# Adding sparse corrections in DRAM for two of four token tiles, and spreading them on the chip for the other two

## The diff under test

For tiles 0 and 1 nothing is spread. SyncE stores their uncorrected rows as soon as `base_ready` says so. A fourth column of `gath` holds the partition's number, so the matmul that picks each token's scale now picks the number of its slice too; VectorE adds the token's row times 64 and gets `index`. GpSimd then issues two indirect DMAs, each of 128 rows of 16 float32, that add `u` to the output in DRAM, seen as rows of 16 columns. They wait for the two stores, the index and `u`. For tile 2 VectorE spreads as before; for tile 3 ScalarE spreads 8 of the 16 columns and VectorE the other 8. VectorE adds both.

```diff
+        pos = sb("pos", [P, 2])
+        index = sb("index", [P, 2], mybir.dt.uint32)
...
-        wide = [vflat[:, D:2 * D], late[:, 2, 0:D], late[:, 2, D:2 * D], late[:, 3, 0:D]]
+        wide = {NT - 2: late[:, 2, 0:D], NT - 1: late[:, 3, 0:D]}
...
-            for i, hf in ((0, 0), (0, 1), (2, 0), (1, 0), (2, 1), (3, 0), (1, 1), (3, 1)):
-                sp.wait_ge(tile_done[i], hf + 1)
-                cols = slice(hf * HALF, (hf + 1) * HALF)
-                sp.dma_start(out[i * P:(i + 1) * P, cols], xres[:, i, cols]).then_inc(stored, 16)
-            sp.wait_ge(stored, 16 * 2 * NT)
+            for i in range(2):
+                sp.wait_ge(base_ready, i + 1)
+                sp.dma_start(out[i * P:(i + 1) * P, :], xres[:, i, :]).then_inc(rows_stored, 16)
+            for i in range(2, NT):
+                for hf in range(2):
+                    sp.wait_ge(tile_done[i], hf + 1)
+                    sp.dma_start(out[i * P:(i + 1) * P, hf * HALF:(hf + 1) * HALF],
+                                 xres[:, i, hf * HALF:(hf + 1) * HALF]).then_inc(stored, 16)
+            sp.wait_ge(rows_stored, 32)
+            sp.wait_ge(stored, 16 * 4)
+            sp.wait_ge(scattered, 32)
...
+            nc.gpsimd.iota(pos[:], [[P * TILES, 2]], base=0, channel_multiplier=TILES,
+                           allow_small_or_imprecise_dtypes=True)
+            nc.gpsimd.iota(gath[:, 3:4], [[0, 1]], base=0, channel_multiplier=1, allow_small_or_imprecise_dtypes=True)
...
+            pool.wait_ge(rows_stored, 32)
+            pool.wait_ge(index_ready, 1)
+            pool.wait_ge(delta_ready, 1)
+            slices = out.rearrange("n (t j) -> (n t) j", j=SLICE)
             for i in range(2):
-                pool.wait_ge(wide_ready, i + 1)
-                for hf in range(2):
-                    r = xres[:, i, hf * HALF:(hf + 1) * HALF]
-                    nc.gpsimd.tensor_tensor(r, r, wide[i][:, hf * HALF:(hf + 1) * HALF],
-                                            ALU.add).then_inc(tile_done[i], 1)
-                    pool.wait_ge(tile_done[i], hf + 1)
+                nc.gpsimd.indirect_dma_start(slices, bass.IndirectOffsetOnAxis(index[:, i:i + 1], 0),
+                                             ubuf[:, 0, i, :], None, compute_op=ALU.add).then_inc(scattered, 16)
...
-                for j in range(SLICE):
+                for j in range(SLICE // 2):
...
-            chain.link(V.tensor_copy(got[:, :, 0:3], psum[:, 4, 0:4 * NT].rearrange("p (i n) -> p i n", n=4)[:, :, 0:3]))
+            chain.link(V.tensor_copy(got[:], psum[:, 4, 0:4 * NT].rearrange("p (i n) -> p i n", n=4)))
+            dve.wait_ge(consts_ready, 2)
+            V.tensor_tensor(index[:], got[:, 0:2, 3], pos[:], ALU.add).then_inc(index_ready, 1)
...
-            for i in range(NT - 1):
-                t3 = [P, TILES, SLICE]
-                V.tensor_tensor(wide[i].rearrange("p (t j) -> p t j", t=TILES),
-                                onehot[:, i, :].bitcast(F32).unsqueeze(2).to_broadcast(t3),
-                                u[:, i, :].unsqueeze(1).to_broadcast(t3), ALU.mult).then_inc(wide_ready, 1)
+            def spread_columns(i, lo, hi):
+
+                V.tensor_tensor(wide[i].rearrange("p (t j) -> p t j", t=TILES)[:, :, lo:hi],
+                                onehot[:, i, :].bitcast(F32).unsqueeze(2).to_broadcast([P, TILES, hi - lo]),
+                                u[:, i, lo:hi].unsqueeze(1).to_broadcast([P, TILES, hi - lo]),
+                                ALU.mult).then_inc(wide_ready, 1)
+
+            spread_columns(NT - 2, 0, SLICE)
+            spread_columns(NT - 1, SLICE // 2, SLICE)
             for i in (NT - 2, NT - 1):
+                dve.wait_ge(wide_ready, i - 1)
                 if i == NT - 1:
                     dve.wait_ge(wide_last, 1)
-                else:
-                    dve.wait_ge(wide_ready, NT - 1)
...
-                nc.tensor.matmul(psum[:, 4, 4 * i:4 * i + 3], ohT[:, i, :].bitcast(F32), gath[:, 0:3], start=True,
+                nc.tensor.matmul(psum[:, 4, 4 * i:4 * i + 4], ohT[:, i, :].bitcast(F32), gath[:], start=True,
```

More of the change, by code:

```diff
@@ L248, in program @@
         delta_ready, wide_ready, wide_last = sem("delta_ready"), sem("wide_ready"), sem("wide_last")
+        index_ready, rows_stored, scattered = sem("index_ready"), sem("rows_stored"), sem("scattered")
         gath_ready, rows_picked, picked = sem("gath_ready"), sem("rows_picked"), sem("picked")
```

## What the kernel has to compute

```python
tok_dims = DIMS[tile_idx]                 # the 16 columns of the token's slice
x_slice = jnp.take_along_axis(xf, tok_dims, axis=1)
...
delta = (b + s * x_local) * output_scale[tile_idx][:, None]
out = jnp.zeros_like(xf).at[jnp.arange(N)[:, None], tok_dims].set(delta)
return x + out.reshape(B, S, D)
```

## Baseline

| | before |
|---|---|
| time, median of 3 runs | 1260.89 us (1260.58 to 1261.55) |
| time of the profiled execution | 1261.58 us |
| its span | 1259.8 us |
| TensorE (PE) busy | 1204.4 us, 96% of the span |
| VectorE (DVE) busy | 786.0 us, 62% |
| ScalarE (ACT) busy | 494.2 us, 39% |
| GpSimd (POOL) busy | 102.5 us, 8% |
| chain that ended last | PE 88%, DVE 8%, the rest 1% or less each |

### Profiler output for the unedited kernel

The page is one execution under the profiler, slowest core; times in us unless marked ns, Lnnn a source line. Parts: engine busy times, 40 slices in busy tenths (PEclk is TensorE's granted clock), DMA queues, the critical chain, the costliest instruction groups (busy, mean ns, idle before and its releaser), DMA issues.

```text
span 1259.8 us, 14767 instructions
## 1 busy us (share of the span) xinstructions
PE 1204.4 (96%) x5874; PEld 1003.4 (80%) x5874; DVE 786.0 (62%) x1068; ACT 494.2 (39%) x718; POOL 102.5 (8%) x149
## 2 busy tenths in 40 slices
PE   6999999999999999999999999999999999999961
PEld 4888888878888888888888888888788887799950
DVE  5332358875756757747657567534455348779997
ACT  4331334453432533444335324412232235666631
POOL 3000000000000000000000000000010113225432
PEclk9999999999999999999999999999999999999985
DMA  5222022242142131330421412241313110000001
GB/s 204 77 94 98 1 102 79 87 137 97 36 165 100 67 134 67 126 109 34 167 101 36 165 68 100 101 167 74 110 67 134 67 36 31 34 1 1 2 2 67
DMA packets 16581, 105.43 MB, mean 84 GB/s; under 512 B 2176, under 2 KB 2304, under 8 KB 4736
## 3 DMA queue, kind: packets, MB, share of 16 engines
q1 hardware_dynamic: 16512, 104.48, 23.0%
HBM read 102.38 MB, written 2.10 MB: 83 GB/s over the span
## 4 chain that ended last, share of the span: by engine, by line
PE 88%; DVE 8%; ACT 1%; issue 1%; POOL 1%; DMA 0%; DVEq 0%; POOLq 0%; ACTq 0%
PE psum L1626 53%; PE psum L1770 23%; PE psum L2016 3%; PE psum L1723 2%; PE psum L2000 2%; PE psum L1967 1%; DVE hmax L1402 1%; PE psum L1636 1%; PE psum L1977 1%; PE psum L1980 1%; PE psum L1972 1%; PE psum L1927 0%; PE psum L1661 0%; DVE xs L1502 0%; DVE stat L891 0%
## 5 line engine op out<-in xcount | busy, mean ns | idle before, releaser
L1626 PE MATMUL psum<-slot,xT 128*128 128x512 f32 x1776 | 450.4, 391 | 0.9 <-issue 0.9
L1626 PEld LDWEIGHTS psum<-slot,xT 128*128 128x128 f32 x1776 | 332.5, 188 | 69.4 <-issue 1.3
L1626 PE MATMUL psum<-xT,slot 128*128 128x512 f32 x744 | 172.3, 391 | 0.6 <-POOL slot L497 0.6
L1770 PE MATMUL psum<-slot,qT 128*128 128x512 f32 x680 | 163.7, 392 | 2.3 <-DVE slot L1061 1.3
L1626 PEld LDWEIGHTS psum<-xT,slot 128*128 128x128 f32 x744 | 138.9, 188 | 30.0 <-POOL slot L497 1.0
L1770 PEld LDWEIGHTS psum<-slot,qT 128*128 128x128 f32 x680 | 126.5, 188 | 28.9 <-issue 3.3
L1770 PE MATMUL psum<-slot,qs 128*128 128x512 f32 x504 | 118.4, 389 | 0.0
L652 ACT CAST slot<-slot_raw 128x2048 fp32r<-128x2048 f32 x39 | 74.8, 1918 | 100.1 <-PE psum L1626 55.9
L1770 PEld LDWEIGHTS psum<-slot,qs 128*128 128x128 f32 x504 | 94.6, 188 | 19.6
L1626 PE MATMUL psum<-xslot,xT 128*128 128x512 f32 x240 | 93.5, 389 | 0.0
L1061 DVE TENSOR_TENSOR slot<-slot_raw,slot 128x2048 fp32r<-128x2048 f32 x39 | 89.0, 2287 | 4.8 <-ACT slot L652 3.6
(11 more groups left out here) (235 smaller groups left out, 1457.8 us busy)
## 6 DMA issues: line engine op xcount, KB each, us to landing
slot_raw<-in_keys_dram SPq DMA_DIRECT2D x25, 1024.0 KB, 4.7
slot_raw<-in_values_dram SPq DMA_DIRECT2D x17, 1024.0 KB, 4.7
xslot_raw<-in_values_dram SPq DMA_DIRECT2D x15, 1024.0 KB, 4.8
xslot_raw<-in_keys_dram SPq DMA_DIRECT2D x7, 1024.0 KB, 4.8
xres<-in_x_dram SPq DMA_DIRECT2D x8, 512.0 KB, 4.5
raw<-in_wq_dram SPq DMA_DIRECT2D x4, 1024.0 KB, 6.4
raw<-in_wk_dram SPq DMA_DIRECT2D x4, 1024.0 KB, 4.7
raw<-in_wv_dram SPq DMA_DIRECT2D x4, 1024.0 KB, 4.8
```

What stands on the lines that cost most here:

```text
L1626: ins = nc.tensor.matmul(dst, st(a), mov(c), start=first and n == 0, stop=last and n == 2, skip_group_check=shared)
L1770: ins = nc.tensor.matmul(psum[:, bank0 + m, :], q_part(f, a, c, m), half_rows(k_buf(g, (K_LO if b else K_HI)[f]), c), start=first and b == ...
```

## A guess before measuring

VectorE was taken to bound the stretch after `u`; its path saves about 5.2 us, less 0.5 us for the indirect DMAs, so 1260.89 - 4.7 = 1256.2 us, range 1254.3 to 1260.0 us.

## On the chip

Change in run time: -0.45%.

| | before | after |
|---|---|---|
| time, median | 1261.18 us (4 runs, 1260.58 to 1261.55) | 1255.14 us (4 runs, 1253.31 to 1255.42) |
| ratio of the times | | 0.9955, 95% interval 0.9943 to 0.9967 |
| time of the profiled execution | 1261.58 us | 1255.42 us |
| its span | 1259.8 us | 1253.5 us |
| `u` ready (start of its last operation + 0.22) | 1246.34 us | 1245.73 us |

The kernel became 6.0 us faster, 0.45%.

What follows compares the result with a forecast made beforehand.

Steps and rivals of the forecast that it cites:

- Its mechanism: Behind `u`, VectorE sets the end; without GpSimd's adds beside it, it ends near 1251.1 instead of 1256.55 us.
- its saving of 4.7 us: Behind `u`: about 5.2 us saved on VectorE's path, less 0.5 us for the indirect DMAs.
- VectorE's work behind `u`: After `u`: one full spread 1.23, half a spread about 0.65, four adds about 2.8; 4.75 us with gaps.
- the last store lands as before: End of the span: still 3.25 us behind VectorE's last add, mostly the last store, 2.1 us of it landing.
- The index and the wider copy: Ahead of `u`: the index add and wider copy cost VectorE at most 0.2 us.
- hidden or end slightly last: Behind `u`: two indirect DMAs, startable at 1246.4 us, hidden if landed by about 1254 us; 0.5 us taken off.
- The estimate of 1 to 3 us: GpSimd behind `u`: making each indirect DMA's set of 128 descriptors takes 1 to 3 us, with no row behind it.
- the 2.1 us for landing: End of the indirect DMAs: landing assumed to take as long as the last store's, 2.1 us.
- The strongest way to a slower kernel: Behind `u`: indirect writes take over 5 us each on GpSimd, one after the other; time near 1263 us.

Runs made afterwards that it cites:

- only the indirect DMAs: Changed kernel with spreads and adds of tiles 2 and 3 left out, their rows stored uncorrected when their base is ready; 1254.62 us, ratio 0.9952.

## Review

### Why the prediction was right

The main cause of the measured 6.0 us is that GpSimd no longer adds beside VectorE. Before, VectorE set the end, and its operations were stretched by GpSimd's adds: four adds took 5.57 us where they take 2.50 us with GpSimd idle. Leaving out GpSimd's four adds alone, with all of VectorE's work kept, shortened the tail, the stretch from `u` to the end of the span, from 13.46 to 8.74 us. That is 4.72 us, where the whole change brought 5.69 us, and the kernel took 1256.62 us. Of the 4.72 us, 4.14 are VectorE's earlier end; 0.58 us lie behind its last add, where the stores of tiles 0 and 1 no longer stand in the last queue. The tails with either part taken away, and with both:

| tail, us | GpSimd adds tiles 0 and 1 | GpSimd does nothing |
|---|---|---|
| VectorE spreads tiles 0, 1, 2 | 13.46 (kernel before) | 8.74 |
| VectorE spreads tile 2 | 10.96 | |
| VectorE spreads tile 2 and half of 3 | | 7.06 |
| the same, and the indirect DMAs | | 7.77 (kernel after) |

GpSimd's adds are worth 4.7 us taken away first and 3.9 us taken away last (10.96 to 7.06), the spreads 2.5 us first and 1.7 us last (8.74 to 7.06). The row of 7.06 us also holds the half spread of tile 3, which VectorE took over from ScalarE: about 0.5 us, since its adds begin 1.75 us after the first spread's start there and 1.26 us after it with one spread. Without this cost both together would have brought 6.9 us instead of 6.4, so the single gains, 4.7 and 2.5 us, overlap by only about 0.3 us. GpSimd's adds are the larger part in either order.

The prediction was 1256.2 us with a range of 1254.3 to 1260.0 us, and 1255.14 us was measured. Its mechanism held; its saving of 4.7 us was too small against 5.69 us in the tail. Step by step:

- VectorE's work behind `u` would shrink from 10.2 to 4.75 us, because its adds would again take the time of an add with GpSimd idle. Right, a little too long: it took 4.27 us. Four adds in a row took 2.49 us, not 2.8, since each begins nearly 0.1 us before the one ahead of it ends, and the one and a half spreads about 1.75 us, not 1.9.
- The end would still come 3.25 us behind VectorE's last add, "the last store lands as before". This term was mis-sized: it was 2.78 us with the indirect DMAs left out. The last store no longer stands behind stores of tiles 0 and 1; before, its issue ended 0.72 us after the add, and with the stores of those tiles moved ahead 0.36 us after it. That is 0.36 of the 0.47 us, a gain of its own that the sum lacked; the rest lies behind the issue and stays unexplained.
- The index and the wider copy would cost up to 0.2 us ahead of `u`. They cost nothing that can be seen: from the start of the last reduction into `gath` to the end of `u` it took 9.28 us before (1237.06 to 1246.34) and 9.29 us after (1236.44 to 1245.73). The 0.16 us of the index add overlap the next operation, which starts 0.08 us later.
- The indirect DMAs, for which no price had been measured, would be hidden or end slightly last, and 0.5 us were taken off. Right in kind: they set the end and add 0.71 us. That the 0.5 us came so near is in part luck, as it was a guess. The estimate of 1 to 3 us for each on GpSimd held with 1.98 and 1.87 us, and the 2.1 us for landing with 2.2 us from the end of GpSimd's share (1250.83 to 1253.06). They did not start at once, as the prediction had it: the first began 0.94 us behind `u`. And the last store beside them landed 2.6 us after its issue instead of 2.3 us.
- The strongest way to a slower kernel needed over 5 us on GpSimd for each indirect DMA. From the start of the first to the end of the second it was 4.16 us for both.

Together these make the 1.0 us by which the saving was forecast too small (4.7 against 5.69 us): 0.5 us from the first point, 0.5 us from the second and 0.2 us from the third, less 0.2 us from the fourth. The medians differ by 6.04 us and the tails by 5.69 us. That rest is well inside the interval of the ratio, which runs from 4.2 to 7.2 us in time, and no part of the change was seen to cause it.

### What to carry to other kernels

Before you move work between VectorE and GpSimd, look whether they run two-input operations on SBUF side by side: a pair of 128x512 adds took 1.67 us here where VectorE's alone takes 0.68 us, so on a path that VectorE sets GpSimd's help took more than it gave: without GpSimd's four adds VectorE ended 4.14 us earlier, and by the 2.50 us of its own four it could have made them itself in about 2.5 us. This is an estimate; a kernel with all eight adds on VectorE was not run. When data is mostly ready early and a sparse part comes late, store the ready part early and let an indirect adding DMA bring the rest; two such DMAs, each of 128 rows of 64 bytes, cost 6.4 us from their data to the end of the span with nothing beside them and 7.8 us beside other work, so they pay only where the path that they relieve is at least that long. And count the stores in the last queue, not only the last one.

### What the runs showed that was not expected

The time in front of the change differs by up to 3.3 us between the profiled executions, and nearly all of it arises in one group of 16 matmuls at 20 us, the first of the first projection, in which the kernels do not differ. Its row (start us, us) in the kernel with VectorE's two spreads left out, and in the one with the indirect DMAs left out:

```profile
19.82 3.93 PE L1661 MATMUL psum<-xT,slot 128*128 128x512 f32 x16 [0.70 <-ACT xT L574]
```

```profile
20.31 6.81 PE L1673 MATMUL psum<-xT,slot 128*128 128x512 f32 x16 [0.68 <-ACT xT L581]
```

| profiled kernel | the 16 matmuls, us | `u` ready, us |
|---|---|---|
| VectorE's two spreads left out | 3.93 | 1243.74 |
| after the change | 5.60 | 1245.73 |
| GpSimd's adds left out | 5.99 | 1246.06 |
| before the change | 6.11 | 1246.34 |
| only the indirect DMAs | 6.16 | 1246.44 |
| indirect DMAs left out | 6.81 | 1247.04 |

The order of the two columns is the same. So the length of this early group moves the end by up to about 3 us, half of what this change is worth, and 0.51 of the 0.61 us in front of the tail between the two kernels of this study lie in it (6.11 against 5.60 us).

The windows of one microsecond show the granted clock. With the two spreads left out (window, us, PE busy, PEclk, DMA share, GB/s):

```profile
17.00:18.00 1.00, 0.87 (x4) 1.00 0.00 0
...
22.00:23.00 1.00, 1.00 (x6) 1.00 0.76 320
```

With the indirect DMAs left out:

```profile
17.00:18.00 1.00, 0.34 (x2) 0.50 0.00 0
...
22.00:23.00 1.00, 1.00 (x3) 0.50 0.86 360
...
25.00:26.00 1.00, 1.00 (x3) 0.50 0.56 66
26.00:27.00 1.00, 1.00 (x5) 0.74 0.80 336
```

In the kernel before:

```profile
17.00:18.00 1.00, 0.87 (x5) 1.00 0.00 0
...
22.00:23.00 1.00, 1.00 (x3) 1.00 0.84 352
```

In the first TensorE kept the clock of 1.00 (2.4 GHz) and the window at 22 us counts six matmuls; in the second it had 0.50 (1.2 GHz) from 17 us until it rose between 26 and 27 us, and that window counts three. By these two alone the clock would be the cause. The kernel before does not fit: its windows from 17 to 28 us all show 1.00, and yet that window counts only three matmuls here too, and the 16 took 6.11 us. With GpSimd's adds left out and with only the indirect DMAs behind `u` it is the same, 1.00 in every window and 5.99 and 6.16 us. So the granted clock in the profile does not account for the length of this group, and why it differs from one execution to another was not found out.

In the profiled executions it is also why the kernel without the two spreads ended only 1.2 us later than the kernel after (spans of 1254.7 and 1253.5 us) although its tail was 3.2 us longer: a single time can hide a few microseconds here, and the tail of the profile does not.
